# Input and projection weights of an attention layer as two fp16 parts under scales found on the chip

## The edit

x (per group of 512 tokens) and the four projection weights of a head (per projection) are scaled by a factor found on the chip, so that their largest magnitude lies near 32768 or below, and then held as two fp16 parts. For the factor VectorE takes the largest magnitude of each partition, a float32 matmul with ones adds these over the partitions, and VectorE turns that bound into the factor and its inverse. ScalarE takes the product of the inverse factors (dq) as the scale of the Silu and the Tanh that empty PSUM. The number and the shapes of the projection matmuls stay. Two unused tiles keep the places of all others in SBUF.

```diff
@@ -77,6 +79,14 @@
         rms = sb("rms", [P, TILES])
         sq_sum = sb("sq_sum", [P, GROUPS, GT])
         nshift = sb("nshift", [P, 4, BT])
+        xmax = sb("xmax", [P, GROUPS, KT])
+        xbig = sb("xbig", [P, GROUPS])
+        xinv = sb("xinv", [P, GROUPS])
+        xscale = sb("xscale", [P, GROUPS])
+        wmax = sb("wmax", [P, PROJ])
+        winv = sb("winv", [P, PROJ])
+        wscale = sb("wscale", [P, PROJ])
+        dq = sb("dq", [P, GROUPS, PROJ])
         stats = sb("stats", [P, 4, BT, 6])
 
         NORMS = NX, NR, NH, NO = range(4)
@@ -89,11 +99,15 @@
 
         att = ExitStack()
 
-        x_hi = sb("x_hi", [P, GROUPS, KT, GT], F32R, att)
-        x_lo = sb("x_lo", [P, GROUPS, KT, GT], F32R, att)
+        x_hi, x_lo = [None] * GROUPS, [None] * GROUPS
+        for g in range(GROUPS):
+            x_hi[g] = sb(f"x_hi{g}", [P, KT, GT], F16, att)
+            x_lo[g] = sb(f"x_lo{g}", [P, KT, GT], F16, att)
+        sb("spare0", [P, GROUPS, KT, GT], F32, att)
         raw = sb("raw", [P, PROJ, HID], F32, att)
-        w_hi = sb("w_hi", [P, PROJ, KT, DH], F32R, att)
-        w_lo = sb("w_lo", [P, PROJ, KT, DH], F32R, att)
+        w_hi = sb("w_hi", [P, PROJ, KT, DH], F16, att)
+        w_lo = sb("w_lo", [P, PROJ, KT, DH], F16, att)
+        sb("spare1", [P, PROJ, KT, DH], F32, att)
         wo_hi = sb("wo_hi", [P, HID], F32R, att)
         wo_lo = sb("wo_lo", [P, HID], F32R, att)
         decays = sb("decays", [P, 2, SEQ], F32, att)
...
@@ -207,6 +225,10 @@
         OT, VT = bank[4], bank[5]
         YB = bank[6:8]
         Q, K, V, G = range(PROJ)
+
+
+        XB = SC[1][:, 400:400 + KT]
+        WB = SC[1][:, 408:408 + PROJ]
 
 
         TR = bank[0:2]
@@ -330,11 +352,31 @@
                     if fresh:
                         pe.wait_ge(x_lo_ok, KT * g + kt + 1)
                     a, b = w_hi[:, j, kt, :], w_lo[:, j, kt, :]
-                    c, d = x_hi[:, g, kt, :], x_lo[:, g, kt, :]
+                    c, d = x_hi[g][:, kt, :], x_lo[g][:, kt, :]
                     mm(PJ[j % 2][:, :], a, c, start=kt == 0, stop=False)
                     mm(PJ[j % 2][:, :], a, d, start=False, stop=False)
                     last = mm(PJ[j % 2][:, :], b, c, start=False, stop=kt == KT - 1)
                 last.then_inc(projected, 1)
+
+            def x_bound(g):
+
+                pe.wait_ge(xmax_ok, KT if g == 0 else KT + g)
+                if g == 0:
+                    pe.wait_ge(winv_ok, 1)
+                elif g == 1:
+                    pe.wait_ge(winv_ok, 2)
+                else:
+                    pe.wait_ge(masked, 2 * (g - 1))
+                mm(XB, ones[:, :], xmax[:, g, :], start=True, stop=True).then_inc(xbound_ok, 1)
+
+            def w_bound(h, j0, j1):
+
+                pe.wait_ge(wmax_ok, 1 if j1 == 1 else h + 2)
+                if not isinstance(h, int) or h > 0:
+                    pe.wait_ge(masked, 2 * (GROUPS * h - 1))
+                elif j0 == 1:
+                    pe.wait_ge(xbig_ok, 1)
+                mm(WB[:, j0:j1], ones[:, :], wmax[:, j0:j1], start=True, stop=True).then_inc(wbound_ok, 1)
 
             def scores(u, b):
 
@@ -401,11 +443,15 @@
                                                    ident[:, :])
                 last.then_inc(x1_turned, 1)
 
-            def unit(h, g, lag1=True, lag2=True, fresh=False, final=False, turn=False):
+            def unit(h, g, lag1=True, lag2=True, fresh=False, final=False, turn=False, next_x=False, next_w=False):
                 u = GROUPS * h + g
                 before2 = h if g >= 2 else h - 1
                 if lag1:
                     scores(u - 1, 0)
+                    if g == 0:
+                        pe.wait_ge(winv_ok, h + 2)
+                    elif fresh:
+                        pe.wait_ge(xbig_ok, g + 1)
                     scores(u - 1, 1)
                 if final:
 
@@ -416,6 +462,8 @@
                 if turn:
                     pe.wait_ge(masked, 2 * u)
                     turn_x1(0, SC)
+                if fresh and g == 0:
+                    w_bound(0, 1, PROJ)
                 if lag2:
                     output(before2, u - 2, 0)
                     output(before2, u - 2, 1)
@@ -424,19 +472,25 @@
                     output(before2, u - 2, 2)
                     output(before2, u - 2, 3)
                 project(h, g, V)
+                if next_w:
+                    w_bound(h + 1, 0, PROJ)
                 if lag1:
                     mix(u - 1)
+                if next_x:
+                    x_bound(g + 1)
                 project(h, g, G)
                 if final:
                     pe.wait_ge(rms_in_ok, 1)
                 turn_v(u)
 
             pe.wait_ge(ident_ok, 1)
+            w_bound(0, 0, 1)
+            x_bound(0)
             for g in range(GROUPS):
-                unit(0, g, g >= 1, g >= 2, fresh=True)
+                unit(0, g, g >= 1, g >= 2, fresh=True, next_x=g < GROUPS - 1, next_w=g == GROUPS - 1)
             with pe.Fori(1, ABS_HEADS + 1) as h:
                 for g in range(GROUPS):
-                    unit(h, g)
+                    unit(h, g, next_w=g == GROUPS - 1)
 
             pe.wait_ge(abs_two_ok, 1)
             pe.wait_ge(masked, 2 * (GROUPS * (ABS_HEADS + 1) - 1))
@@ -590,12 +644,17 @@
 
             def split_x(g, kt):
 
-                act.wait_ge(xraw_in[kt] if g == 0 else xraw_in[KT + g - 1], 16)
-                fn(x_hi[:, g, kt, :], resid[:, 4 * g + kt, :], ACT.Copy).then_inc(x_hi_ok, 1)
-
-            def evacuate(u, j):
+                act.wait_ge(xscale_ok, g + 1)
+                fn(x_hi[g][:, kt, :], resid[:, 4 * g + kt, :], ACT.Identity,
+                   scale=xscale[:, g:g + 1]).then_inc(x_hi_ok, 1)
+
+            def evacuate(u, g, j, first_unit):
 
                 act.wait_ge(projected, PROJ * u + j + 1)
+                if j == Q:
+                    act.wait_ge(dq_ok, 1 if first_unit else u + 2)
+                if j == K and first_unit:
+                    act.wait_ge(dq_ok, 2)
                 if j in (Q, K):
                     wait(act, scored, 2 * u)
                     dst = (q_t, k_t)[j][:, :]
@@ -607,9 +666,9 @@
                     dst = g_t[:, :]
                 src = PJ[j % 2][:, :]
                 if j == G:
-                    fn(dst, src, ACT.Tanh, scale=0.5).then_inc(evacuated, 1)
+                    fn(dst, src, ACT.Tanh, scale=dq[:, g, j:j + 1]).then_inc(evacuated, 1)
                 else:
-                    fn(dst, src, ACT.Silu).then_inc(evacuated, 1)
+                    fn(dst, src, ACT.Silu, scale=dq[:, g, j:j + 1]).then_inc(evacuated, 1)
 
             def square(u):
                 act.wait_ge(gate_done, u + 1)
@@ -672,8 +731,9 @@
 
             def unit(h, g, lag1=True, split=None, first_row=False):
                 u = GROUPS * h + g
+                first_unit = isinstance(h, int) and u == 0
                 for j in (Q, K, V):
-                    evacuate(u, j)
+                    evacuate(u, g, j, first_unit)
                     if j == Q:
                         split_q(u)
                         if lag1:
@@ -685,12 +745,12 @@
                             exps2(0, 0)
                     if j == K:
                         split_k(u)
-                    if j == K and split:
+                    if j == V and split:
                         for kt in range(KT):
                             split_x(split, kt)
                 if lag1:
                     square(u - 1)
-                evacuate(u, G)
+                evacuate(u, g, G, first_unit)
                 copy_v(u)
 
             act.wait_ge(dist_ok, 2)
@@ -836,18 +896,60 @@
             v = nc.vector
             stt, tt, ts = v.scalar_tensor_tensor, v.tensor_tensor, v.tensor_scalar
 
-            def split_w(h, j):
-
-                if isinstance(h, int) and h == 0 and j == Q:
+            def bound_x(g, kt0, kt1):
+
+                dve.wait_ge(xraw_in[kt0] if g == 0 else xraw_in[KT + g - 1], 16)
+                v.tensor_reduce(xmax[:, g, kt0:kt1], resid[:, 4 * g + kt0:4 * g + kt1, :], axis=AX_X, op=ALU.max,
+                                apply_absolute_value=True).then_inc(xmax_ok, 1)
+
+            def scale_x(g):
+
+                dve.wait_ge(xbound_ok, g + 1)
+                v.tensor_reduce(xbig[:, g:g + 1], XB, axis=AX_X, op=ALU.max).then_inc(xbig_ok, 1)
+                dve.wait_ge(xbig_ok, g + 1)
+                ts(xinv[:, g:g + 1], xbig[:, g:g + 1], 1.0 / SPLIT_TOP, TINY, ALU.mult, ALU.add).then_inc(xinv_ok, 1)
+                dve.wait_ge(xinv_ok, g + 1)
+                v.reciprocal(xscale[:, g:g + 1], xinv[:, g:g + 1]).then_inc(xscale_ok, 1)
+
+            def bound_w(h, j0, j1):
+
+                if j1 == 1:
                     dve.wait_ge(wq_in, 16)
                 else:
                     dve.wait_ge(wraw_in, 16 * h + 16)
+                v.tensor_reduce(wmax[:, j0:j1], raw[:, j0:j1, :], axis=AX_X, op=ALU.max,
```

(71 more changed lines are left out.)

## What the kernel has to compute

```python
qkv = silu(x @ Wqkv.T)                  # 16 heads x (q, k, v) x 128
# per head, causal in a sequence: decayed q k^T, times v
out = attention(q, k, v, slope)
out = out * rsqrt(mean(out * out) + eps) * norm_w
gate = sigmoid(x @ Wg.T)
y = gate * out @ Wo.T
x = layernorm(x + y)                    # then WKV and the feed-forward part
```

## Baseline

| | |
|---|---|
| time, median of 3 runs | 1419.56 us (1418.47 to 1419.6) |
| the profiled execution: its time, its span | 1418.99 us, 1417.3 us |
| mean granted TensorE clock, as a share of full speed | 0.982 |
| busy share of the span: PE, VectorE, ScalarE, GpSimd | 96%, 66%, 45%, 21% |
| PE busy from 178 to 578 us, and from 578 to 978 us | 395.45 us, 399.98 us of 400 each |
| VectorE busy in the same two stretches | 255.69 us, 257.12 us |
| projection matmuls (L334, L335, L336), share of the chain | 17%, 16%, 16% |
| longest waits of TensorE in the first 1080 us | 6.8 us for the first x_lo, 3.3 us for abs_two |
| a lone float32 matmul of 2 columns by ones (L443), mean | 362 ns |
| VectorE reduction of 128x1024 float32 (L982), mean | 1211 ns |

### Profiler output for the unedited kernel

How to read it: one execution, slowest core, us unless ns; L and a number is a source line. 1 busy time by engine, 2 the same in 40 slices (tenths; PEclk the granted TensorE clock), 3 DMA queues, 4 the chain that set the end, 5 groups by cost and what they waited for, 6 DMA issues and landing times.

```text
span 1417.3 us, 21087 instructions
## 1 busy us (share of the span) xinstructions
PE 1355.4 (96%) x6898; PEld 1059.0 (75%) x6898; DVE 932.4 (66%) x1711; ACT 637.2 (45%) x1198; POOL 296.3 (21%) x212
## 2 busy tenths in 40 slices
PE   7999999998999999999999999999995769999997
PEld 6888888887888888888888888888884435555553
DVE  6566665665676766576666666555669576888763
ACT  5433434342433343434334343434343457888764
POOL 2210101110111010111101011101017444555540
PEclk9999999999999999999999999999998799999999
DMA  5011111110101010101111010000000010111000
GB/s 201 1 34 72 59 37 59 37 67 30 45 23 54 28 44 22 44 22 44 37 37 44 22 44 8 30 7 30 23 31 30 15 38 22 45 44 45 30 16 30
DMA packets 14437, 55.03 MB, mean 39 GB/s; under 512 B 2112, under 2 KB 2112, under 8 KB 12096
## 3 DMA queue, kind: packets, MB, share of 16 engines
q1 hardware_dynamic: 14400, 54.55, 11.2%
HBM read 50.35 MB, written 4.19 MB: 38 GB/s over the span
## 4 chain that ended last, share of the span: by engine, by line
PE 84%; DVE 6%; issue 4%; ACT 3%; POOL 2%; DMA 1%; SPq 0%; DVEq 0%; POOLq 0%; ACTq 0%
PE bank L334 17%; PE bank L336 16%; PE bank L335 16%; PE bank L383 4%; PE bank L385 4%; PE bank L384 4%; PE bank L480 3%; PE bank L481 3%; PE bank L349 2%; PE bank L365 2%; PE bank L373 2%; PE bank L346 1%; DVE bb L1082 1%; PE bank L347 1%; PE bank L348 1%
## 5 line engine op out<-in xcount | busy, mean ns | idle before, releaser
L334 PE MATMUL bank<-x_hi,w_hi 128*128 128x512 f32 x1024 | 413.7, 404 | 8.1 <-DVE x_lo L909 6.8
L336 PE MATMUL bank<-x_hi,w_lo 128*128 128x512 f32 x1024 | 401.9, 392 | 0.0
L335 PE MATMUL bank<-x_lo,w_hi 128*128 128x512 f32 x1024 | 400.4, 391 | 0.0
L1301 POOL TENSOR_TENSOR sq_sum<-sq_sum,o_sq 128x512 f32<-128x512 f32 x64 | 104.3, 1630 | 857.9 <-ACT o_sq L617 857.9
L894 DVE TENSOR_TENSOR resid<-resid,bank 128x512 f32<-128x512 f32 x256 | 173.5, 686 | 148.2 <-PE bank L385 148.2
L334 PEld LDWEIGHTS bank<-x_hi,w_hi 128*128 128x128 f32 x1024 | 193.4, 189 | 47.7 <-issue 9.1
L336 PEld LDWEIGHTS bank<-x_hi,w_lo 128*128 128x128 f32 x1024 | 193.0, 188 | 42.9
L335 PEld LDWEIGHTS bank<-x_lo,w_hi 128*128 128x128 f32 x1024 | 193.8, 189 | 36.9
L900 DVE SCALAR_TENSOR_TENSOR gated<-g_t,bank 128x512 f32<-128x512 f32 x64 | 43.9, 687 | 173.4 <-PE bank L365 173.4
L612 ACT ACTIVATE v_t<-bank 128x512 f32<-128x512 f32 x64 | 38.2, 597 | 182.9 <-PE bank L336 182.9
L480 PE MATMUL bank<-tern,xq_hi 128*128 128x512 f16 x256 | 100.2, 391 | 16.0 <-ACT hid L728 16.0
(11 more groups left out here) (147 smaller groups left out, 2426.6 us busy)
## 6 DMA issues: line engine op xcount, KB each, us to landing
w_raw<-w_ffn SPq DMA_DIRECT2D x32, 512.0 KB, 3.3
raw<-w_heads SPq DMA_DIRECT2D x15, 1024.0 KB, 4.8
raw<-w_heads SPq DMA_DIRECT2D x17, 256.0 KB, 2.7
x_in<-x_rows SPq DMA_DIRECT2D x8, 512.0 KB, 4.0
val<-ctx_t SPq DMA_DIRECT2D x8, 512.0 KB, 3.3
out<-y_out SPq DMA_DIRECT2D x8, 512.0 KB, 2.6
resid<-x_t SPq DMA_DIRECT2D x3, 1024.0 KB, 9.6
resid<-x_t SPq DMA_DIRECT2D x4, 256.0 KB, 4.1
```

Of the source, the lines that this page charges most:

```text
L334: mm(PJ[j % 2][:, :], a, c, start=kt == 0, stop=False)
L335: mm(PJ[j % 2][:, :], a, d, start=False, stop=False)
L336: last = mm(PJ[j % 2][:, :], b, c, start=False, stop=kt == KT - 1)
L1301: g_.tensor_tensor(sq_sum[:, g, :], sq_sum[:, g, :], o_sq[:, :], ALU.add).then_inc(sq_added, 1)
```

## Expected

The prediction took the kernel to be bound by TensorE where the change acts, mostly by projection matmuls. It summed 1419.5 - 49 + 5.5 + 3 + 5 + 2 = 1386 us, 8 times in 10 within 1374 to 1400.

## On the chip

The kernel now needs 1.1% less time.

| | before | after |
|---|---|---|
| time, median | 1419.24 us (4 runs) | 1403.53 us (4 runs, 1402.29 to 1405.46) |
| ratio, 95% interval | | 0.9892 (0.988 to 0.9905) |
| span of the profiled execution | 1417.3 us | 1400.0 us |
| mean granted clock | 0.982 | 0.982 |

The account below looks back on a forecast made before the run.

Parts of the forecast that it names:

- 49 us for the type: Projection matmuls on TensorE: fp16 instead of float32 saves 0.77 us per unit, 49 us over 64 units.
- the costs: Terms added on the path: 5.5 us K's later start, 3 next groups' bounds, 5 heads' bound matmuls, 2 head boundaries.
- 5.5 us for K: At the start: finding the scales first makes K's projection begin near 19 us instead of 13.55, 5.5 us lost.
- 3 us for the bounds of the next groups: Early units: TensorE waits for the next x group's bound, some 2 us in unit 0, 3 us in all.
- The bound matmuls of the heads: TensorE's order: one four-column float32 matmul for each of 15 further heads, about 0.3 us each, 5 us.
- The head boundary: Head boundaries: Q's w_hi and w_lo are ready almost as late as TensorE wants them, priced at 2 us.
- The rival by which the kernel gets slower: Bound-scale-split chain misses VectorE's queue; TensorE waits about 3.5 us at 15 boundaries; about 1438 us; slower: 0.05.

## Afterwards

### Why the direction was right and the size wrong

**What decided the time.** The fp16 type shortens the distance between the 3072 projection matmuls from about 0.228 to 0.216 us, on an engine that hardly rests in the attention. With the types changed alone the kernel took 1387.13 us against 1418.1, 31 us less. Finding and applying the scales then gives back about half: the last unit of the attention comes 16.4 us later in the changed kernel than with the types alone. Together that is the measured 1403.53 against 1419.24 us.

**The step that failed: 49 us for the type.** The runs with the types alone gained 31 us, 18 less than this term; the costs, forecast at 15.5 us and measured at about 16.4, were nearly right. The prediction took 2.86 us for a float32 projection behind short matmuls, 2.71 behind output matmuls, 2.59 for an fp16 one, and so 0.77 us less in each of 64 units. The fp16 side was right to the hundredth. The ordinary unit became 0.54 us shorter (16.45 to 15.91), and just as much with the types alone: 64 times 0.54 is 35 us, 14 us less than the term. Of the 4 us that are left to the measured 31, about 1 stands at the heads' first units, which gained 0.46 us instead of 0.54, and 1 behind the attention; the rest was not traced. Two parts of the 0.77 were not there to be gained.

- About 0.16 us of it was the tail of other matmuls. A start in the record was taken for the moment at which the matmul before it was done. Ahead of Q and G stand plain float32 matmuls of 128 columns, each in two records, and they take 0.22 us, not the 0.14 that the distance to the next float32 record shows. The 0.08 seemed to belong to the projection (its first matmul: 0.31 us, the others 0.23). Behind the change it is still there, ahead of the first fp16 matmul. With the short matmul moved to the front of the scores it moved along, and the time didn't fall; with that matmul made float32r, the fp16 matmul followed 0.07 us behind. So it is the float32 pair's own cost, which the projection's type did not remove. The clue stood in the trace of before: four transposes took 0.35 us ahead of float32r matmuls and 0.43 ahead of fp16 ones:

```profile
1181.33 0.60 PE L490 MATMUL bank<-ident,hid 128*128 128x128 f32 x4
1181.76 0.38 PE L480 MATMUL bank<-tern,xq_hi 128*128 128x512 f16 x1
```

- The rest, some 0.05 to 0.07 us, is in the stretches between the projections: taken from the end of a projection, the six output matmuls behind Q take 1.40 us where they took 1.37, and the six behind K 1.38 where they took 1.36. Why, no run shows.

**The start, forecast at 5.5 us for K and 3 us for the bounds of the next groups: K right, the whole 2 us too low.** K's projection began at 18.68 us instead of 13.55, 5.1 later, and TensorE waited 1.3 us for the bound of the second group. In all, the first unit ended 8.6 us later than with the types alone. Units 1 and 2, which wait for the bounds of x of the next group, took 0.55 and 1.46 us more than with the types alone, so that the start cost 10.6 us, measured from the types alone, instead of 8.5. The chain was as forecast: all of x, its maxima, the matmul with ones at 9.14 us, three small operations of about 0.16 us, the first copy on ScalarE, its remainder on VectorE, and then the first matmul at 12.00. What wasn't forecast is the clock: the first eight matmuls of Q and those of K from 18.9 to 22.3 us ran 0.43 us apart, at the level of 1.2 GHz; the granted clock from 18.6 to 22.3 us was 0.54 (for Q's the profile states 1.00, and only the distances show the level). Before Q the engine had done two short matmuls in 12 us, and before K it had waited 2.1 us; the kernel before paid for its own cold matmuls while x was still coming in, and had K at full speed from 13.55 us (0.23 us apart). K's slow matmuls cost about 1.7 us, worked out from their distances. The Trainium skill, "TensorE: Matmul & The Clock Gate" (The HAM clock gate), has these two levels and the rule that the engine starts out at the lower one; the trace agrees with its 426.7 ns for 512 columns at that level.

**The bound matmuls of the heads, forecast at 0.3 us each: nearly right.** They cost 0.23 us; without them the last unit of a head took 15.91 instead of 16.14 us. Over 15 heads that is 3.5 us.

**The head boundary, where the Q weights of a new head were forecast to be ready 2 us late in all: right.** TensorE now waits 0.16 to 0.35 us for w_lo at 13 boundaries, 3.4 us in all. What counts is less, since the first unit of a head was longer than the others before the change too: it became 0.39 us shorter in the ternary heads (16.72 to 16.33) where an ordinary unit became 0.54 shorter, and over 15 heads that loses some 2.3 us. About half of it comes with the types alone (16.26 us, waits of 0.16 to 0.22 us). With the heads' weight bounds taken out the unit and its wait stayed, so the chain of the bounds is not the cause. With the last scores matmul shortened, the ordinary units became 0.26 us shorter still and these did not, and their waits grew by 0.27 us: here VectorE's split of the weights sets the time. The rival by which the kernel gets slower, VectorE's queue too long for that chain, didn't come about: VectorE rose from 66% to 72% and kept its room.

**A cost at the end that nobody counted: 1.1 us.** In the last unit TensorE waited 1.1 us for the masked scores behind this row of VectorE (start, us):

```profile
1036.01 1.28 DVE L941 TENSOR_SCALAR dq<-winv,xinv 128x4 f32<-128x4 f32 x1
```

Four values take 0.22 us elsewhere. GpSimd added 128x512 squares from 1035.54 us for 1.68 us, and VectorE's small operation ended when that did. In the three other profiled kernels with scales it took 1.24 to 1.28 us at the same place. That it waited for GpSimd is read from the two times only; no run took GpSimd's work away. The last unit took 18.11 us, against 16.97 with the types alone.

**The sum with the measured terms, by the profiled executions.** With the types alone the last unit of the attention came 34.1 us earlier than before (1034.59 against 1068.71 us). The scales take back 8.6 us in the first unit, 2.0 in units 1 and 2, 3.5 with the bound matmuls, 1.1 in the last unit and 1.2 in the others, nearly all in the first units of the heads: 16.4 in all. That leaves 17.7 us, of which the spans show 17.3 and the medians of the runs 15.7. A sum from one execution each is good to 1 or 2 us only. The first transposes came between 29.7 and 31.5 us in the four profiled kernels with this start, and the unit with the wait for abs_two took 22.8 to 24.5 us over all six, 22.9 in the changed kernel's and 24.1 before, which flatters the difference. Why float32r matmuls of 512 columns follow each other about 12 ns more slowly than fp16 ones stays open; no run took the weight load apart from the stream.

### What to carry to other kernels

Where an engine is full, measure a stretch from before the operations ahead of it to after those behind it, in both types, before multiplying it by the number of units: the start of a record can lie ahead of the true handover, and a matmul's seeming extra time may be its neighbour's. Price a narrower type by the distance between starts, not by the busy time or the weight loads, and look at the plain float32 matmuls in between: one such matmul of 128 columns made float32r, which gives up its exact product, was worth 0.13 us, as much as the type change gave in a whole projection. And a factor that has to be found on the chip before the first matmul costs once in full, at the start, and here the lower clock came on top; for the later heads the matmul of the bound cost 0.23 us each.

### What the runs showed of the hardware

- Matmuls of 128x512 follow each other every 0.216 us in fp16, every 0.226 to 0.230 us in float32r, both with the clock granted in full. The Trainium skill, "TensorE: Matmul & The Clock Gate" (Part 1, on the 2.5 ns beyond the columns), has 215.7 ns for 512 columns; the fp16 rows agree, the float32r rows are above it.
- A weight load takes 98 ns in fp16 and 189 ns in float32r. Both are shorter than the distance of 512-column matmuls; whether the longer one has a part in the 12 ns between the types, no run shows. The same page (Fast Weight Load) lets 128-column weights that aren't float32 load about twice as fast; the ratio of these rows is 1.9.
- A plain float32 matmul of 128 columns stands as two records and takes 0.22 us ahead of an fp16 matmul; behind one of float32r the fp16 matmul starts after 0.07.
- Taking the scale of an activation from a tile instead of none lengthened the 128x512 Silu from 598 to 687 ns; it wasn't on the path.
